# Attention with a routed MLP in one stream of steps: where the small jobs stand, two jobs a tile, logits in another bank

**Profile.** One profiled execution on the slowest core, in us unless ns is written; L12 is line 12 of the kernel. 1 busy time (PEld: TensorE's weight loads), 2 busy tenths in 40 slices (PEclk: granted clock), 3 DMA queues, 4 the chain that ended last, 5 costly groups with the idle time before them and its releaser, 6 DMA issues.

```text
span 736.6 us, 18524 instructions
## 1 busy us (share of the span) xinstructions
PE 588.1 (80%) x7919; PEld 272.7 (37%) x7919; DVE 435.3 (59%) x806; ACT 376.1 (51%) x533; POOL 212.6 (29%) x278
## 2 busy tenths in 40 slices
PE   0638978797987888889789887897898898889575
PEld 0213723434433343344344333433443343335242
DVE  1856279575865555667557554665676567648400
ACT  0402017564663666546446664664464465537454
POOL 3996038771003141100003230200000000005772
PEclk9955559899999999999999999999999999989878
DMA  5283033136000010221110010130120000001114
GB/s 127 87 252 83 1 127 108 45 90 160 21 28 13 9 55 13 73 60 45 50 49 16 14 55 9 56 85 26 34 81 13 15 15 12 13 4 36 52 38 115
DMA packets 44533, 40.23 MB, mean 55 GB/s; under 512 B 7267, under 2 KB 36515, under 8 KB 44451
## 3 DMA queue, kind: packets, MB, share of 16 engines
q1 hardware_dynamic: 39907, 34.64, 16.5%
q0 software_dynamic: 2048, 4.23, 2.0%
q10 hardware_dynamic: 2496, 0.17, 0.3%
HBM read 23.08 MB, written 15.67 MB: 53 GB/s over the span
## 4 chain that ended last, share of the span: by engine, by line
PE 54%; DVE 18%; issue 11%; POOL 9%; ACT 4%; DMA 2%; SPq 1%; ACTq 1%; POOLq 0%
PE PS L827 30%; DVE MXP L668 8%; PE PS L978 8%; PE PS L937 6%; PE PS L931 4%; POOL ZALL L471 3%; POOL slot_x L462 3%; DVE U L779 2%; PE PS L906 2%; DVE U L778 2%; ACT U L541 2%; PE PS L942 1%; DVE HID L788 1%; PE PS L952 1%; PE PS L903 1%
## 5 line engine op out<-in xcount | busy, mean ns | idle before, releaser
L668 DVE TENSOR_REDUCE MXP<-PS 128x1 f32<-128x512 f32 x512 | 341.6, 689 | 236.7 <-PE PS L827 235.2
L541 ACT ACTIVATE U<-PS 128x1024 f32<-128x1024 f32 x256 | 256.6, 1023 | 93.9 <-PE PS L827 93.0
L827 PE MATMUL PS<-KS,QS 96*32 96x512 bf16 x2048 | 216.1, 407 | 26.2 <-DMA KS<-split_scr 13.3
L827 PE MATMUL PS<-QS,KS 99*32 99x512 bf16 x2048 | 160.9, 385 | 3.3 <-ACT U L541 3.2
L978 PE MATMUL PS<-U,VST 128*32 128x256 f32 x2048 | 157.4, 383 | 0.6 <-ACT U L541 0.6
L827 PEld LDWEIGHTS PS<-KS,QS 96*32 96x32 bf16 x2048 | 55.6, 95 | 153.0 <-DVE MXP L668 95.5
L416 POOL TENSOR_TENSOR RES<-RES,U 128x256 f32<-128x256 f32 x16 | 11.6, 728 | 265.1 <-DVE U L804 265.1
L978 PEld LDWEIGHTS PS<-U,VST 128*32 128x32 f32 x2048 | 66.8, 112 | 42.6 <-issue 9.0
L827 PEld LDWEIGHTS PS<-QS,KS 99*32 99x32 bf16 x2048 | 59.2, 98 | 47.6 <-ACT U L541 9.2
L389 POOL CAST NMP<-NMF 128x16 bf16<-128x16 f32 x48 | 9.9, 206 | 152.1 <-DVE NMF L675 150.1
L937 PE MATMUL PS<-WGU,U 128*128 x78 | 44.8, 657 | 6.1 <-DVE U L804 2.2
(11 more groups left out here) (127 smaller groups left out, 531.2 us busy)
## 6 DMA issues: line engine op xcount, KB each, us to landing
QS<-split_scr SPq DMA_DIRECT2D x48, 128.0 KB, 2.8
KS<-split_scr SPq DMA_DIRECT2D x48, 128.0 KB, 3.1
split_scr<-PARTS SPq DMA_DIRECT2D x14, 384.0 KB, 3.2
U<-slot_x SPq DMA_DIRECT2D x39, 65.0 KB, 1.8
slot_y<-U SPq DMA_DIRECT2D x39, 64.0 KB, 1.5
slot_x<-U SPq DMA_DIRECT2D x1, 2275.0 KB, 10.1
RES<-in_x_dram SPq DMA_DIRECT2D x8, 256.0 KB, 5.0
out_dram<-RES SPq DMA_DIRECT2D x3, 512.0 KB, 3.2
```

The lines of the kernel that those rows point to most:

```text
L541: nc.scalar.activation(PR[:, (v % 2) * 2 + hp], PS[:, 2 * hp:2 * hp + 2, :], ACT.Exp, scale=SCALE).then_inc(p_done, 1)
L668: nc.vector.tensor_reduce(MXP[:, i % 2, j // 2, j % 2:j % 2 + 1], PS[:, 4 + j % 2, :], AX.X, ALU.max).then_inc(a_max, 1)
L827: last = mm(dst[cols], lhsT[:, cols], rhs, **flags)
```

**Starting point.**

| | before |
|---|---|
| median of 3 runs | 735.57 us (735.39 to 736.07) |
| profiled execution, own time | 738.42 us |
| its span | 736.6 us |
| PE busy / weight loads | 588.1 us (80%) / 272.7 us |
| DVE busy | 435.3 us (59%) |
| ACT busy | 376.1 us (51%) |
| POOL busy | 212.6 us (29%) |

**Task.**

```python
xn = layernorm(x)
q, k, v = (xh @ V^T) @ U^T + b            # per head, heads of width 16, rank 32
attn = softmax(q @ k^T / 4) @ v           # 4 batches x 8 heads x 1024 x 1024
normed = layernorm(xn, ln_w, ln_b)        # 4096 tokens x 128
logits = normed @ router_w                # 8 experts, argmax, sigmoid of the maximum as weight w
routed = silu((normed*w) @ g_e) * ((normed*w) @ u_e) @ d_e     # inner width 256
shared = silu(normed @ sh_gate) * (normed @ sh_up) @ sh_down
out = x + attn + (xn + routed + shared)
```

**Modification.**

- Jobs are placed by a table of distances (NEED): a kind of job keeps the next two or three steps free of other jobs where its readers take that long, instead of the next free step.
- A tile takes two jobs: "tile" holds the down product of the tile two back, the transposes of the hidden rows of the tile ahead and the transpose of its own rows, and "gu" stays. There are 41 tile jobs and 39 gu jobs, in place of 40 yx, 39 gu and 39 ht. The tile's buffers in SBUF are single instead of double.
- The logits leave bank 7: they are made chunk by chunk after each transpose of z, into bank 6, which the first values wait for. The z jobs stand 4 steps apart instead of 3.
- Scatters and gathers go out two in three steps (32 of them over 48 steps) instead of one a step, and the scatters, gathers and the addition of the gathered rows stand later in the stream.
- On the way to the first stack: the factors have their own semaphore with 6 transfers instead of sharing one with 12; the input's third and later chunks wait for the factors; the first stack's 12 loads are issued by two queues; GpSimd does the second normalization before it clears the values' buffer; the first two chunks' values go to banks 0 and 1; the residuals of the first two chunks are added later.
- The projections of later chunks use two buffers for the transposed input, and move to other steps, as do the shared MLP's jobs.

```diff
...
+    NEED = {"tile": 2, "gu": 3, "gate": 3, "up": 2, "down": 2, "out": 2, "rank": 2, "q": 2, "k": 2, "x": 1, "v": 1, "z": 2, "nm": 1}
     taken, AT = {}, {}
+    def fits(n, kind):
+        return (n not in taken and all(n + d not in taken for d in range(1, NEED[kind]))
+                and all(NEED[taken[n - d][0]] <= d for d in range(1, 4) if n - d in taken))
+
     def place(n, kind, k):
-        while n in taken:
+        while not fits(n, kind):
             n += 1
...
     for j in range(NHALF_G - 1):
-        place(BPH * (j + 1) + 5, "out", j)
+        place(BPH * (j + 1) + 4, "out", j)
     place(NGAP, "out", NHALF_G - 1)
     for c in range(NCH):
-        place(3 * c - LEAD + 2, "z", c)
-    ROUTE = place(-22, "lg", 0) + 1
+        place(4 * c - LEAD + 2, "z", c)
+    LOGITS = AT["z", NCH - 1] + 3
+    ROUTE = LOGITS + 1
     RANK = place(ROUTE + 8, "rank", 0) + 1
-    TILE0, TILE_STEP = 80, 9.0
-    for k in range(NS + 1):
-        n = place(TILE0 + int(k * TILE_STEP), "yx", k)
+    TILE0, TILE_STEP = 86, 9.1
+    for k in range(NS + 2):
+        n = place(TILE0 + int(k * TILE_STEP), "tile", k)
         if k < NS:
-            n = place(n + 2, "gu", k)
-            place(n + 3, "ht", k)
-    for c, n in zip(range(2, NCH), (-8, 14, 112, 134, 240, 262)):
-        n = place(n, "x", c)
-        n = place(n + 3, "q", c)
-        n = place(n + 3, "k", c)
-        place(max(n + 3, (c // 2 - 1) * 4 * NU // B + 3 if c >= 4 else 0), "v", c)
-    for c in range(NCH):
-        n = 40 + 52 * c
+            place(n + 3, "gu", k)
+    for b, n in zip(range(1, B), (4, 100, 220)):
+        for c in (G * b, G * b + 1):
+            n = place(n, "x", c)
+            n = place(max(n + 2, AT["k", c - 1] + 15 if c % 2 else 0), "q", c)
+            n = place(n + 2, "k", c) + 10
+        for c in (G * b, G * b + 1):
+            place(4 * NU // B * (b - 1) + 3 if b > 1 else AT["k", c] + 2, "v", c)
+    for c, n in zip(range(NCH), (8, 30, 54, 150, 200, 300, 440, 460)):
         for i in range(IC):
-            n = place(n, "gate", c * IC + i) + 4
-            n = place(n, "up", c * IC + i) + 4
+            n = place(n, "gate", c * IC + i) + 3
+            n = place(n, "up", c * IC + i) + 2
         place(n, "down", c)
...
-    LOW_AT = {AT["k", c] + 8: c for c in range(2, NCH)}
-    PARTS_AT = {AT["k", c] + 14: c for c in range(2, NCH)}
-    XN_AT = {max(AT["x", c] - 8, -LEAD + 8 * c): c for c in range(2, NCH)}
+    LOW_AT = {AT["k", c] + 6: c for c in range(2, NCH)}
+    PARTS_AT = {AT["k", c] + 11: c for c in range(2, NCH)}
+    XN_AT = {AT["x", c] - 8: c for c in range(2, NCH)}
     PIECE_AT = {}
...
             PIECE_AT[first + 2 * piece] = (g, piece)
-    SCATTER = RANK + 18
-    GATHER = AT["yx", NS] + 8
-    ADD = GATHER + NT + 4
+    SCATTER_AT = {RANK + 19 + 3 * t // 2: t for t in range(NT)}
+    GATHER = AT["tile", NS + 1] + 4
+    GATHER_AT = {GATHER + 3 * t // 2: (t + NT - TB) % NT for t in range(NT)}
+    ADD = max(GATHER_AT) + 4
+    assert ADD < NGAP and AT["down", NCH - 1] < ADD
     OUTS_BEFORE_ADD = len([j for j in range(NHALF_G) if AT["out", j] + 2 <= ADD])
...
-        N_W, N_W2, N_W3 = 12, 3, 2 + IC
+        N_F, N_W, N_W2, N_W3 = 6, 6, 3, 2 + IC
         N_GROUP = 2 * NSLOT
...
+        def load_piece(queue, g, piece):
+
+            slot, k = divmod(piece, 2)
+            T, which = ((QS, Q_PART), (KS, K_PART))[k]
+            b, half = divmod(g, G)
+            heads = slice(half * HG * DH, (half + 1) * HG * DH)
+            src = split_scr[k, which[slot], heads, b * S:(b + 1) * S].rearrange("(h d) t -> d h t", h=HG)
+            queue.dma_start(T[slot:KR:NSLOT, g % NBUF, :, :], src).then_inc(group_in[g % NBUF], 16)
+
         @block.sync
...
                 t = slice(c * TC, (c + 1) * TC)
+                if c == 2:
+                    sp.wait_ge(f_in, 16 * N_F)
                 sp.dma_start(RES[:, t, :], x_t[:, t, :]).then_inc(x_in[c], 16)
...
                          ONEB[:, :].unsqueeze(1).to_broadcast([NPART, NBUF * HG * S // P, P])).then_inc(ones_in, 16)
-
-            def load_piece(g, piece):
-                slot, k = divmod(piece, 2)
-                T, which = ((QS, Q_PART), (KS, K_PART))[k]
-                b, half = divmod(g, G)
-                heads = slice(half * HG * DH, (half + 1) * HG * DH)
-                src = split_scr[k, which[slot], heads, b * S:(b + 1) * S].rearrange("(h d) t -> d h t", h=HG)
-                sp.dma_start(T[slot:KR:NSLOT, g % NBUF, :, :], src).then_inc(group_in[g % NBUF], 16)
...
             sp.wait_ge(pre_out, 16 * 4)
-            for piece in range(N_GROUP):
-                load_piece(0, piece)
+            for piece in range(0, N_GROUP, 2):
+                load_piece(sp, 0, piece)
             sp.wait_ge(consts, 2)
...
             for piece in range(N_GROUP):
-                load_piece(1, piece)
+                load_piece(sp, 1, piece)
             sp.dma_start(SHGU[:, 0:I], sh_gate).then_inc(w2_in, 16)
...
                     load_rows(k + 2)
-                if kind == "yx" and k:
-                    sp.wait_ge(misc_read, IX["yx", k] + 1)
-                    sp.dma_start(slot_y[(k - 1) * P:k * P, :], YS[:, (k - 1) % 2, :]).then_inc(ys_out[(k - 1) % 2], 16)
-                if n == AT["yx", 0] - 4:
+                if kind == "tile" and k >= 2:
+                    sp.wait_ge(misc_read, IX["tile", k] + 1)
+                    sp.dma_start(slot_y[(k - 2) * P:(k - 1) * P, :], YS[:, k % 2, :]).then_inc(ys_out[k % 2], 16)
+                if n == AT["tile", 0] - 3:
                     sp.wait_ge(scat_out, 16 * NT)
...
                             sp.wait_ge(s_ps, 2 * UPG * (g - NBUF + 1))
-                    load_piece(g, piece)
+                    load_piece(sp, g, piece)
             for b in range(B - 1):
...
             NF = 6 * G
-            pool.wait_ge(w_in, 16 * N_W)
+            pool.wait_ge(f_in, 16 * N_F)
             nc.gpsimd.tensor_tensor(FACBD[:, :, :, :, :, :].rearrange("p k f g j d -> p (k f g) j d"),
...
             root(1)
+            normalize_twice(0)
+            normalize_twice(1)
             o.done(nc.gpsimd.memset(VST[:, :, :, :, :, :], 0.0))
             nc.gpsimd.memset(VST[:, :, :, :, :, DH:DH + 1], 1.0).then_inc(vst_zero, 1)
-            normalize_twice(0)
-            normalize_twice(1)
             for c in range(2, NCH):
...
                            allow_small_or_imprecise_dtypes=True).then_inc(route_consts, 1)
-            residual(0)
-            residual(1)
-
             for n in range(-LEAD, NGAP + 3):
...
                     add_output(k)
+                if n in (-12, -8):
+                    residual((n + 12) // 4)
                 if n in XN_AT:
...
                     split_low(LOW_AT[n - 2])
-                if SCATTER <= n < SCATTER + NT:
-                    t = n - SCATTER
+                if n in SCATTER_AT:
+                    t = SCATTER_AT[n]
                     if t == 0:
...
                                             in_=ZALL[:, t, :], in_offset=None).then_inc(scat_out, 16)
-                if GATHER <= n < GATHER + NT:
-                    t = n - GATHER
-                    if t == 0:
+                if n in GATHER_AT:
+                    t = GATHER_AT[n]
+                    if n == GATHER:
                         for s in range(2):
...
                         pool.wait_ge(scat_out, 16 * NT)
-                    t = (t + NT - TB) % NT
                     pool.indirect_dma_start(out=ZALL[:, t, 0:D], out_offset=None, in_=slot_y[:, :],
...
             for k, (u, v) in enumerate(((UqT, Vq), (UkT, Vk), (UvT, Vv))):
-                act.dma_start(FAC[:, k, 0, :, :], v.rearrange("(g h) r d -> (h r) g d", g=G)).then_inc(w_in, 16)
-                act.dma_start(FAC[:, k, 1, :, :], u.rearrange("(g h) r d -> (h r) g d", g=G)).then_inc(w_in, 16)
+                act.dma_start(FAC[:, k, 0, :, :], v.rearrange("(g h) r d -> (h r) g d", g=G)).then_inc(f_in, 16)
+                act.dma_start(FAC[:, k, 1, :, :], u.rearrange("(g h) r d -> (h r) g d", g=G)).then_inc(f_in, 16)
             for k, t in enumerate((bq, bk)):
                 act.dma_start(BQK[:, k:k + 1], t.rearrange("h (d o) -> (h d) o", o=1)).then_inc(w_in, 16)
-            act.dma_start(BVR[:, :], bv.rearrange("h d -> (h d)").partition_broadcast(P)).then_inc(w_in, 16)
             for k, t in enumerate((ln_w, ln_b)):
...
             act.dma_start(RW[:, :], router_w).then_inc(w_in, 16)
+            act.dma_start(BVR[:, :], bv.rearrange("h d -> (h d)").partition_broadcast(P)).then_inc(w_in, 16)
             act.wait_ge(consts, 2)
...
             middle(1, 1)
+            act.wait_ge(pre_out, 16 * 4)
+            for piece in range(1, N_GROUP, 2):
+                load_piece(act, 0, piece)
             act.wait_ge(vst_zero, 1)
...
                 act.wait_ge(v_ps, c + 1)
-                place_values(c, 6 + c).then_inc(v_ev, 1)
+                place_values(c, c).then_inc(v_ev, 1)
...
             def read_job(kind, k):
```

(95 more changed lines are left out.)

**Forecast.** TensorE was taken as the engine nearest its limit, waiting mostly for bank 7 to be read. The terms 28 + 4 + 3 + 5 + 6 + 4 = 50 us gave about 686 us, range 662 to 712.

**Effect.** Change in run time: -11.7%.

| | before | after |
|---|---|---|
| median | 735.48 us (735.24 to 736.07, 4 runs) | 649.75 us (649.22 to 650.3, 4 runs) |
| ratio | | 0.8833, 95% interval 0.8818 to 0.8849 |
| span of the profiled execution | 736.6 us | 647.5 us |

The account below looks back on a forecast made before the run.

Parts of the forecast that it names:

- Handovers of bank 7: In the stream: distances and fewer handovers take away most waits of jobs right behind another for bank 7's reading; 28 us.
- what VectorE's row maxima and ScalarE's exponentials would take back: In the stream: part of the 30.9 us of waits is not won, as these come closer to ending last.
- Way to the first stack: Before the stream: factors no longer wait for a late small weight, 4 us; stack loads split over two queues, 3 us.
- The term of 4 us for the factors: Before the stream: factors no longer wait for a last small weight that landed 6.78 us after its issue; about 4 us.
- The 3 us for issuing the stack's twelve loads from two queues: Before the stream: twelve loads issued 0.59 us apart by one queue become six on each of two; 3 us.
- Logits in pieces: On the z steps: logits that held TensorE for 13.75 us in one piece are spread, part filling gaps; 5 us.
- Scatters spread out: Earlier stalls of TensorE for negated maxima, blocked by GpSimd's scatters, shrink; about 6 us.
- The end: Near the end: the 11.1 us stall goes, mostly lost again because later gathers, addition and last store follow; 4 us gained.
- The way to a slower end that the prediction named: Tiles wait for ScalarE 39 times some 1 us, gathers and addition add 10 us; near 742 us, slower chance 0.04.

**Why the prediction was wrong: a direction that held, a term that was missing and one put too low.**

The main cause of the 85.7 us is that the stretch in which the experts' tiles run, steps 96 to 448, went from 465.6 to 384.2 us, and it has two parts of about one size. The jobs of the shared MLP left this stretch for steps where TensorE stood idle: moved alone, with nothing else changed, they took the kernel from 734.84 to 696.69 us. And jobs no longer stand close behind each other: with the distances alone undone, the changed kernel went from 649.75 back to 686.88 us. In the stretch itself the chain of these kernels adds up: the move alone took 45.1 us, the distances 32.2 us, and 4.1 us lie between the kernel with the move alone and the changed kernel without distances (two jobs a tile among the differences): 81.4 us, each from one traced execution.

By kind of time, TensorE's idle time in the stretch fell by 49.0 us, for which the forecast had 28 us, and its busy time by 32.4 us, for which it had nothing. These are the two steps of the prediction that failed; a third, smaller one is the end of the kernel, which was forecast shorter and became longer.

Point by point:

- **Handovers of bank 7: forecast 28 us for the distances and two jobs a tile together; the distances undone alone cost 37 us.** A job right behind another waits until VectorE or ScalarE has read bank 7, and this mechanism was right. The step that failed is the size of the term. The forecast started from the three largest rows of such waits, 30.9 us, and let what VectorE's row maxima and ScalarE's exponentials would take back, by coming closer to ending last, outweigh all the smaller rows. But all rows of this kind in the tiles' stretch add up to 65.3 us before and 13.1 us after, and the row maxima took back only 5.2 us (TensorE waits 5.5 us for them there, 0.3 us before). VectorE itself still waits 107.4 us for TensorE's scores there (174.2 before), which is nearly all of its idle time. A cut for the next limit has to be checked against that engine's own waits, which were in the trace.
- **Where work stands: forecast nothing, measured 38 us.** The sum had no term for the shared MLP's jobs, whose work is the same before and after. But the price of a microsecond of TensorE differs by place. Extra products in the middle of the kernel before, 18.1 us of TensorE's busy time, made it 16.2 us slower; the same products at its two ends cost nothing (ratio 0.9985, 0.9966 to 1.0003). TensorE had idle time of 101.9 - 85.9 = 16.0 us in the first 96 steps and 57.9 - 36.7 = 21.2 us after step 448; of these, 8.9 and 11.1 us were waits for the negated row maxima that GpSimd makes, and the extra products cut these waits to 1.6 and 2.5 us. Taking the jobs out of the crowded part also took away close neighbours on bank 7: of the 45.1 us that the stretch lost by the move, 24.4 are TensorE's busy time and 20.7 its idle time.
- **Two jobs a tile: no term of its own in the forecast, measured 11 us alone.** Counted by the jobs that stand closer than the table of distances asks (78 before, 57 with two jobs a tile alone) it should have given more. With jobs still side by side the waits for bank 7 fell by 12.6 us in the tiles' stretch, and the wait for the row maxima rose there from 0.3 to 10.1 us: in that kernel the row maxima did take back what the prediction feared. That two jobs a tile are worth more with the distances, by the room that they leave, is argued; three jobs a tile with the distances was not run.
- **Way to the first stack (the first loaded queries and keys): forecast 4 + 3 = 7 us, measured 10.8 us.** The term of 4 us for the factors was too small: TensorE's wait for the combined factors was 15.5 us before and 7.9 after, 7.6 us less. The forecast took only the landing of the last small weight. The 3 us for issuing the stack's twelve loads from two queues did not come: the issuing took 4.2 us instead of 7.7, but TensorE's first product of the stack started 9.99 us after the first of these loads was issued, against 10.35 before (the DMA engines were busy for 0.83 of that time, 0.64 before). The rest stands where the forecast had no term: VectorE's normalization of the second chunk took 1.36 us instead of 4.07. So it is luck that the 3.2 us left beside the factors come near the term of 3 us.
- **Logits in pieces: forecast 5 us, measured 4.3 us** for steps -48 to 0 as a whole; they were not run alone.
- **Scatters spread out: forecast 6 us.** In steps 0 to 96 TensorE waited 8.9 us for the negated maxima before and not at all after; the time of these steps fell by 1.9 us, although the products of more chunks of the shared MLP stand in them (moved alone, such jobs made these steps 1.8 us longer). The scatters were not run alone.
- **The end: forecast 4 us gained, measured 9.3 us lost.** That the gathers and the addition would set the end was seen; the size and the sign were not. TensorE's wait of 11.1 us for the last negated maxima is gone and it ends at 627.6 us, but GpSimd's 32 gathers start at 587.3 us, come 1.25 us apart, the addition takes 8.5 us, and the span ends at 647.5 us. The step that failed is that the gathers' later start was priced at less than the stall it removed: seen from step 448 the first gather starts 15.6 us later than before. With the tiles begun 6 steps earlier the first gather came 4.7 us and the median 3.8 us earlier.
- **The way to a slower end that the prediction named**, 39 waits of some 1 us for ScalarE's three reads of a tile job, is not in the trace: no row of TensorE's waits in the tiles' stretch is for these reads. Its other half, some 10 us behind the stream, came true with the 9.3 us above. Its 742 us is not the sum of its own prices, which give 686 + 39 + 10 = 735 us.

**What to carry to other kernels.**

Lay two traces of a pipelined stream on the same steps and read busy and idle time by stretch: here the same work cost most of its time where the engine is busy all along (16.2 us for 18.1 us of added products) and nothing where it waits for something else, so a move of jobs deserves a term of its own in a forecast. Adding the same extra work in two places prices the places before anything is moved. A chain of jobs over one buffer pays for every close neighbour: 0.6 to 0.9 us of waiting for each in these kernels (22.2 us for 37, 12.6 for 20 and 21.7 for 23). Add up all rows of such a wait, not the largest three. Merging jobs without giving them room gave 11 us here, because the next limit took most of it back.

**What was not expected of the hardware.**

TensorE's clock fell in a stretch where the kernel was otherwise in full stream. In the kernel before, while TensorE waited for the negated maxima:

```profile
125.00:140.00 15.00, 9.53 (x130) 4.63 (x129) 5.32 (x9) 6.40 (x10) 11.49 (x17) 0.77 0.32 103
```

The granted clock was 0.77 there on average, between its levels of 1.2 and 2.4 GHz. It was 1.00 up to 131 us, 0.68 from 131 to 134 us, when TensorE stood in a wait of 5.5 us and ran nothing, 0.50 from 134 to 137 us, and 1.00 again from 140 us. With the extra products at the ends the clock of steps 0 to 96 was 1.00, against 0.95, and that of the last stretch 0.95 against 0.85: a part of the added work may so have come back as clock. The Trainium skill, "TensorE: Matmul & The Clock Gate", section "What's actually happening", says that the throttled state is the default and that activity releases it; the two kernels agree with it, by the clocks just given. How much of the free work at the ends is idle time filled and how much is clock was not taken apart by a run. An estimate: in the middle the 96 extra groups added 18.1 us of busy time, 0.19 us each, so the 80 groups that fell into the first 96 steps and the end are some 15 us; TensorE's busy time there rose by 6.9 + 3.8 = 10.7 us, which leaves some 4 us for the clock.

One instruction of VectorE was slow beside GpSimd. In the kernel before, the second chunk's normalization on VectorE and the clearing of the values' buffer on GpSimd ran at the same time:

```profile
21.37 4.07 DVE L629 TENSOR_SCALAR XN<-RES,MV,RSTD 128x128 f32<-128x128 f32 x4 [1.13 <-POOL RSTD L361]
21.29 3.50 POOL L421 MEMSET VST<- 128x4096 f32 x1
```

and after the change, which puts GpSimd's second normalization ahead of the clearing:

```profile
13.80 1.36 DVE L642 TENSOR_SCALAR XN<-RES,MV,RSTD 128x128 f32<-128x128 f32 x4 [1.13 <-POOL RSTD L373]
```

Of the eight instructions of L629 before, the longest took 3.50 us and the median one 0.34 us; after, the longest took 0.48 us. In the trace after, the clearing runs from 20.79 to 24.30 us; two short instructions of VectorE beside it (L635, L636) took 0.72 and 0.65 us instead of 0.17 and ended as it ended, while others ran beside it at their usual length. That the clearing held VectorE up is what the two traces suggest; no run moved it alone.
